# Both layers of the third and fourth shared chunk moved into the loop over expert items

### What is the reference?

```python
xf = x.reshape(-1, Cc)                              # 2048 tokens x 128
logits = jax.nn.relu(xf @ Wr1 + br1) @ Wr2 + br2
gates = jax.nn.softmax(logits, axis=-1)
tg, ti = jax.lax.top_k(gates, K)                    # K = 2 of E = 8
tg = jax.nn.softmax(tg / K, axis=-1)
out = jax.nn.silu(xf @ Ws1 + bs1) @ Ws2 + bs2       # the shared expert, 128 -> 512 -> 128
for e in range(E):
    h = jax.nn.silu(xf @ We1[e] + be1[e]) @ We2[e] + be2[e]
    w = jnp.sum(tg * (ti == e), axis=-1)
    out = out + w[:, None] * h
return out.reshape(Bb, Tt, Cc)
```

### What does the change do?

The matmuls of `shared1(2)` and `shared2(2)` leave their places around `slots`. `shared1(2)` goes, one block each, into items 2 to 5, and `shared2(2)`, one output tile each, into items 7 to 10. `shared1(3)` goes from items 12 to 15 to items 18 to 21, and `shared2(3)` from behind the last item into items 23 to 26. The blocks of chunks 2 and 3 all use bank 6, and both sums bank 7. `add_shared(2)` moves from item 8 to item 12, `add_shared(3)` from the end to item 28.

```diff
-        LAST = 3 * WR
+        MID, LAST = 2, 18
         def sum_bank(c):
-            return bank[(4, 5, 7, 6)[c]]
+            return bank[(4, 5, 7, 7)[c]]
         def shared_bank(c, b):
-            return bank[b if c < NCH - 1 else 6 + b % 2][:]
+            return bank[b if c < 2 else 6][:]
...
-            for b in range(NI):
-                shared(2, b)
             x_out(0)
...
+                if MID <= n < MID + NI:
+                    shared(2, n - MID)
                 if LAST <= n < LAST + NI:
-                    shared(NCH - 1, n - LAST)
+                    shared(3, n - LAST)
...
-                if n == 2 * WR:
+                if n == MID + NI + CT + 2:
                     add_shared(2)
+                if n == LAST + NI + CT + 2:
+                    add_shared(3)
...
-            add_shared(3)
...
             def shared1(c, bs=range(NI)):
+                if c == 2 and bs[0] == 0:
+                    pe.wait_ge(f["tr_i"], (k + 1) * RUN["tr_i"])
                 for b in bs:
-                    if c == NCH - 1 and b == 1:
-                        pe.wait_ge(f["x"], NCH - 1 + k * RUN["x"])
-                    if c == NCH - 1 and b >= 2:
-                        pe.wait_ge(f["h"], c * NI + b - 1 + k * RUN["h"])
-                    elif 0 < c < NCH - 1:
-                        pe.wait_ge(f["h"], (c - 1) * NI + b + 1 + k * RUN["h"])
+                    if c >= 2:
+                        pe.wait_ge(f["h"], c * NI + b + k * RUN["h"])
+                    elif c == 1:
+                        pe.wait_ge(f["h"], b + 1 + k * RUN["h"])
...
-            def shared2(c):
-                pe.wait_ge(f["h"], c * NI + NI + k * RUN["h"])
-                if c == NCH - 1:
-                    pe.wait_ge(f["tr_i"], (k + 1) * RUN["tr_i"])
-                for n in range(CT):
+            def shared2(c, ns=range(CT)):
+                if ns[0] == 0:
+                    pe.wait_ge(f["h"], c * NI + NI + k * RUN["h"])
+                    if c == NCH - 1:
+                        pe.wait_ge(f["x"], NCH - 1 + k * RUN["x"])
+                for n in ns:
...
-            shared1(2)
             for r in range(4):
                 slots(r)
-            shared2(2)
...
                 else:
-                    pe.wait_ge(f["h"], (NCH - 1) * NI + k * RUN["h"])
+                    pe.wait_ge(f["h"], 2 * NI + k * RUN["h"])
...
                 layer2(n)
+                if MID <= n < MID + NI:
+                    shared1(2, (n - MID,))
+                if MID + NI + 1 <= n < MID + NI + 1 + CT:
+                    shared2(2, (n - (MID + NI + 1),))
                 if LAST <= n < LAST + NI:
-                    shared1(NCH - 1, (n - LAST,))
-            shared2(3)
+                    shared1(3, (n - LAST,))
+                if LAST + NI + 1 <= n < LAST + NI + 1 + CT:
+                    shared2(3, (n - (LAST + NI + 1),))
```

More of the change, by code:

```diff
@@ L704, in shared2 @@
                                                 start=(b == 0), stop=(b == NI - 1))
-                last.then_inc(f["l2"], 1)
+                if ns[-1] == CT - 1:
+                    last.then_inc(f["l2"], 1)
             for c in range(NCH):
```

### Where does the old version spend its time?

The page is one execution under the profiler, slowest core; times in us unless marked ns, Lnnn a source line. Parts: engine busy times, 40 slices in busy tenths (PEclk is TensorE's granted clock), DMA queues, the critical chain, the costliest instruction groups (busy, mean ns, idle before and its releaser), DMA issues.

```text
span 743.5 us, 14374 instructions
## 1 busy us (share of the span) xinstructions
PE 647.6 (87%) x4493; PEld 457.7 (62%) x4493; DVE 540.6 (73%) x1289; ACT 483.7 (65%) x1219; POOL 399.7 (54%) x390
## 2 busy tenths in 40 slices
PE   4898997898898968999994798999999959899990
PEld 2356454454444425789994566666666646798990
DVE  5985997997997994855554688777777856754555
ACT  6778995896895866267663466766566554367660
POOL 3926998997996872277772121112221002477760
PEclk9995999999998999999998599999999989999996
DMA  6900000000000002011114000000000011111115
GB/s 160 277 1 0 1 2 0 0 2 1 0 0 2 1 5 110 4 55 52 50 52 135 1 1 1 2 1 2 1 2 1 2 48 67 30 54 49 54 45 173
DMA packets 24851, 26.85 MB, mean 36 GB/s; under 512 B 5605, under 2 KB 17434, under 8 KB 24778
## 3 DMA queue, kind: packets, MB, share of 16 engines
q1 hardware_dynamic: 20458, 17.29, 7.6%
q0 software_dynamic: 4320, 8.64, 3.9%
HBM read 16.48 MB, written 9.44 MB: 35 GB/s over the span
## 4 chain that ended last, share of the span: by engine, by line
PE 51%; DVE 12%; DMA 2%; ACT 2%; issue 2%; POOL 1%; DVEq 0%; SPq 0%; POOLq 0%
PE banks L763 10%; PE banks L772 9%; PE banks L1103 7%; PE banks L1136 3%; PE banks L1832 3%; PE banks L1117 3%; PE banks L1108 3%; PE banks L693 2%; PE banks L702 2%; DMA arena<-results 2%; DVE X L667 1%; DVE conv L1625 1%; DVE st_six L281 1%; PE banks L1124 1%; DVE arena L940 1%
## 5 line engine op out<-in xcount | busy, mean ns | idle before, releaser
L1323 POOL TENSOR_TENSOR conv<-conv,bcr 128x512 f32<-128x512 f32 x128 | 160.0, 1271 | 28.7 <-DVE conv L1625 27.3
L1625 DVE TENSOR_TENSOR_SCAN conv<-decay,banks 128x512 f32<-128x512 f32 x128 | 149.3, 1204 | 16.7 <-PE banks L1832 9.3
L1832 PE MATMUL banks<-conv,ident 128*128 128x512 f32 x256 | 140.6, 632 | 15.3 <-DVE xnT L1632 11.0
L863 ACT ACTIVATE arena<-banks,ngm 128x128 f32<-128x128 f32 (+1 forms) x256 | 86.6, 422 | 69.4 <-DVE ngm L933 69.4
L422 ACT ACTIVATE conv<-banks,arena 128x128 f32<-128x128 f32 x240 | 68.5, 369 | 35.8 <-PE banks L763 35.1
L1033 POOL TENSOR_SCALAR arena<-arena,own 128x256 f32<-128x256 f32 x28 | 25.3, 920 | 111.0 <-ACT arena L889 111.0
L1449 ACT ACTIVATE decay<-arena,Am 128x510 f32<-128x510 f32 x128 | 84.8, 713 | 0.0
L772 PE MATMUL banks<-we,conv 128*128 (+1 forms) x624 | 82.8, 276 | 0.8 <-ACT conv L422 0.7
L457 POOL DMA_INDIRECT arena<-rows_x,trow x64 | 63.4, 991 | 33.2 <-issue 16.1
L463 POOL DMA_INDIRECT results<-arena,trow x64 | 66.0, 1031 | 23.1 <-issue 14.6
L772 PEld LDWEIGHTS banks<-we,conv 128*128 128x128 f32 x624 | 75.9, 192 | 1.4 <-ACT conv L422 1.4
(11 more groups left out here) (255 smaller groups left out, 1253.6 us busy)
## 6 DMA issues: line engine op xcount, KB each, us to landing
rows_x<-D SPq DMA_DIRECT2D x16, 256.0 KB, 2.3
arena<-results SPq DMA_DIRECT2D x8, 512.0 KB, 6.8
we<-in_L_ffn_We SPq DMA_DIRECT2D x1, 2048.0 KB
we<-in_L_ffn_We SPq DMA_DIRECT2D x8, 256.0 KB
X<-in_L_attn_a_x SPq DMA_DIRECT2D x4, 256.0 KB, 3.9
arena<-rows_x,trow POOLq DMA_INDIRECT x64, 2.5
results<-arena,trow POOLq DMA_INDIRECT x64
out<-X SPq DMA_DIRECT2D x4, 256.0 KB, 2.3
```

Source lines behind the costliest of these rows:

```text
L863: last = nc.scalar.activation(PR[:, t % 2, j, at:at + kw], score_bank(t, j)[:, at:at + kw], ACT.Exp, bias=ngm[:, t % 2, h, qt, w:w + 1])
L1323: nc.gpsimd.tensor_tensor(hst[:, u, :], hst[:, u, :], Csb[:, i % 2, :], ALU.mult).then_inc(m3_hc, 1)
L1625: nc.vector.tensor_tensor_scan(hst[:, u, :], decay[:, u, :, :].rearrange("p b t -> p (b t)"), src[:], 0.0, ALU.mult, ALU.add).then_inc(m3_ ...
L1832: nc.tensor.matmul(bank[4 + h][:], ident[:], hst[:, u, :], start=(m == 0 and u < 2), stop=(m == NP - 1 and u >= 2)).then_inc(m3_ns, 1)
```

### What were the times without the change?

| what | us |
| --- | --- |
| time, median of 3 runs (range) | 753.0 (752.35 to 753.09) |
| the profiled execution's own time / its span | 745.3 / 743.5 |
| PE busy (share of the span) | 647.6 (87%) |
| DVE / ACT / POOL busy | 540.6 / 483.7 / 399.7 |
| waits of PE within the 39 items, first run of the block (both in its first two groups) | 0.9 and 0.3 |
| the first `layer1` (8 matmuls), first run / second run of the block | 1.16 / 2.03 |
| mean granted TensorE clock, share of full speed | 0.942 |

### What did the forecast say?

The prediction took TensorE to bound the loop over the 39 items, so added matmuls cost their full time. It summed 753.0 + 21.6 (moved matmuls) - 1.2 (earlier table) + 1.6 (lower clock) = 775 us, range 770 to 780.

### Did it help?

Run time went up by 3.3%.

The changed kernel takes 777.21 us (median of 6 runs, 775.72 to 777.98) against 752.8 us of the kernel before measured with it (6 runs, 746.8 to 755.89): the ratio is 1.033, 95% interval 1.0291 to 1.0368, so it is about 24 us slower. Measured once more beside other runs it was 774.63 us against 751.48 us, ratio 1.0301 (1.0245 to 1.0356).

What follows compares the result with a forecast made beforehand.

Steps and rivals of the forecast that it cites:

- The price of a piece: In the item loop, a shared1 block adds 0.85 to 0.86 us, shared2(2) about 3.7 us; all pieces 21.6 us, both runs.
- The old places were free: Around the slot table and behind the last item, shared2(2) and shared2(3) ran under waits, so removing them returns almost nothing.
- The earlier slot table: Before the loop, the table could end at 311.4 instead of 312.0 us: about 0.6 us back, 1.2 us over both runs.
- The lower clock at the start of the loop: With only short TensorE bursts before the loop, a lower granted clock is likelier there: 1.5 to 2 us over both runs.
- The way to the other side: Loop starts earlier, added matmuls fill TensorE idle time: about 751 us; chance of faster by over 0.2% put at 0.01.

### Why the time rose, and where the prediction held

**The main cause.** The change took 21 us of TensorE work from places where TensorE had nothing better to do and put it into the loop over the 39 expert items, which TensorE alone bounds. Both loops together grew from 156.3 to 179.6 us, by 23.3 us, where the kernel as a whole took 24 us more; of that, 21.1 us are the moved matmuls themselves. This is shown by dose and by parts. With only the second layer of the fourth chunk moved into the loop the loops grew by 6.95 us (the kernel took 758.9 us). With the whole change but that layer put back behind the loop they were 7.4 us shorter than in the changed kernel (768.8 us). With the moved pieces cut to a quarter of their matmul work, at the same places and with the same waits, they were 15.6 us shorter (754.7 us), so the waits, the shared bank and the order of the pieces are not what costs. And with matmuls of the old size, read by nobody, left in the emptied places in front of the loop as well, 21.3 us of the rise stayed in the loops (769.3 us), so the emptied front is not what costs them either.

**The price of a piece: right.** The prediction read from the items with a shared piece that a 128x512 block adds 0.86 us, and put an output tile at a quarter of 3.7 us. Measured were 0.86 and 0.89 us, 21.1 us for all of them against 21.6 predicted. By the Trainium skill, "TensorE: Matmul & The Clock Gate", section "Back-to-back issue gap", the gap of an isolated matmul of N columns is about N/2.4 + 2.5 ns at the full clock, and a stream of weight loads and matmuls of 128 columns takes about 81 ns for each. The f32 records here follow neither figure as it stands: eight of 128 columns take 0.89 us, 111 ns each, and two of 512 columns 0.86 us, 430 ns each, both twice what the formula gives (55.8 and 215.8 ns).

**The old places were free: right.** The layers moved out of the front had run under the wait for the table, the gathers and VectorE's copies; the one moved out of the tail ran under the way of the last results through DRAM. After the change VectorE waited 5.75 us for these results instead of 4.35, and from the last layer2 to the combination it was 9.55 us against 9.89.

**The earlier slot table: right in kind, a little too large.** The prediction gave 1.2 us back over both runs, as VectorE's comparisons end only 0.6 us after the old start of the slot matmuls. Measured were 0.44 + 0.47 = 0.9 us: TensorE waited 0.66 to 0.74 us for each of the last three groups of comparisons, so VectorE sets the time of the table, and no longer the work in front of it.

**The lower clock at the start of the loop: right.** The prediction put 1.5 to 2 us on it. With TensorE busy for 6.3 us of the stretch in front of the loop instead of 12.4, the granted clock there fell from 1.00 to 0.76 and 0.70, and the first layer1 of the first run took 2.07 us instead of 1.16. The second run began at 1.2 GHz in both kernels (2.03 and 2.08 us) but stayed there longer, so that its first layer2 took 1.79 us instead of 1.06. With matmuls of the old size, read by nobody, in the emptied places, the stretch was back at 1.00, the first layer1 at 1.17 us, and the loops 2.0 us shorter. That is the size predicted.

**The attention block: not considered.** The prediction gave no time to the attention block between the two runs. It took 211.4 and 213.2 us in the two profiles of the changed kernel against 208.7 in the profile of before, at a granted clock of 0.91 and 0.90 instead of 0.93. What makes it longer is read from the profiles: behind the combination TensorE ran at 1.2 GHz for the first 24 us or so in all eight profiles, and in the long ones the return to 2.4 GHz came later, so that from 24.5 to 32.0 us behind the combination the granted clock was 0.74 and 0.50 in the two profiles of the changed kernel against 1.00 before. Why it came later stays open. It was late in four of five profiles with an emptied front and in none of three with a full one, but each kernel variant has only one or two profiles, and the kernel with a quarter of the moved work, whose front is as empty, had it early (208.2 us). It is not the missing work behind the loop, as the block stayed at 209.0 us with that work moved away alone and at 211.3 with it put back. With the shared matmuls in front of the loop cut to 2 columns and moved nowhere, the kernel took 755.9 us against 751.5, 4.4 us more, of which the loops hold 1.7.

**The sum.** Predicted were 775 us, with a range of 770 to 780; measured were 777.2 and 774.6. Of the rise of 24 us the loops hold 23.3 (21.1 of moved matmuls and about 2 of lower clock), and the table gives back 0.9. The remaining 2 have the size of the longer attention block, though single executions of the unchanged kernel lie between 744.7 and 755.9 us, so 2 us can't be pinned on it. That the total agrees so well is partly luck. If one adds to the median of before only what the loops and the stretches in front of them gained or lost, the estimate is 5 us too high for the kernel with unread matmuls in the emptied places (774.2, measured 769.3) and for the one with a quarter of the moved work (759.7, measured 754.7), and 3.6 too low for the one with the front cut to 2 columns (752.2, measured 755.9). So up to 5 us outside the loops are not accounted for, either way.

**The way to the other side** that the prediction named, idle time of TensorE in the loop that takes up the new work, did not exist: TensorE is busy for all but 0.35 us of each loop after the change, and the loops start only 0.44 and 0.47 us sooner behind the first comparison.

### What carries over to other kernels?

Before spreading work into a loop, ask which engine bounds that loop and which one has time where the work stands now: matmuls that run under a wait for another engine or for a DMA are free (here their going made the way over the table 0.9 us shorter in all), and in a loop that TensorE bounds they cost their full length, wherever in the item they go. Moving work out of the front of a chain pays only up to the next thing that the chain waits for, here VectorE's comparisons. And work that keeps TensorE busy through a wait may pay twice: here the loops started at 1.2 GHz without it, which cost 2.0 us. Before two profiles are compared as wholes, see which stretches run the same code: here 4.7 us of their difference lay ahead of the change.

### What did the runs show of the hardware?

- TensorE, busy for 6.3 us of a 13.9 us stretch (3.1 us of it at the start, the rest in bursts of under 1 us), was granted 0.76 and 0.70 of its clock there and started the loop at 1.2 GHz; busy for 12.4 us of 14.4 us it was granted 1.00. Matmuls put there that nobody reads bought back 2.0 us of the loops, for 0.9 us of later table.
- The same code at the same place, from the router's first matmul to the first comparison, took 16.58 us in one execution of the changed kernel, at a granted clock of 1.00, and 17.96 us at 0.87 in another. By the Trainium skill, "TensorE: Matmul & The Clock Gate", section "What's actually happening", the number of slow matmuls varies between runs of one kernel, with where it starts relative to the gate. The trace agrees that it varies; what sets it was not measured.
- The attention block, the same code in every kernel, took 208.2 to 209.0, 211.3 to 211.4 or 213.2 us, in step with how soon TensorE was back at 2.4 GHz: from 24.5 to 32.0 us behind the combination the granted clock was 1.00, 0.74 to 0.75 or 0.50.
- The half clock costs only where TensorE has work to do. With the fourth chunk's second layer moved away from behind the loop it lasted 30.6 us instead of about 24, but 6.2 us of it lay in the wait ahead of the combination, and the attention block took 209.0 us against 208.7.
